# A chain of four attention layers: instruction orders placed anew, two idle products fewer, and the context rounded in two halves

## What was changed

In all four tables steps change places. At the start ScalarE's order goes from `split0.wk0 split0.wk1 split0.wk2 split0.wk3 split0.wq0 ctx0.0` to `split0.wk0 ctx0.0 split0.wk1 ...`, VectorE's from `split0.wk0 sides0.0 split0.wk1 ctx0.0` to `split0.wk0 sides0.0 ctx0.0 split0.wk1`, and TensorE's from `ctx0.0 marks0.0 k0.0 k0.1 k0.2` to `ctx0.0 k0.0 k0.1 marks0.0 k0.2`; the other moves lie in all four layers, most of them by a few places. Each of two runs of two idle products becomes one. The context is rounded and subtracted half by half (each half has 128 of its 256 features), and the first product of `k0.0` waits for each half pass by pass. In all context products the second and third pass change places.

```diff
 TENSOR_ORDER = """
-ctx0.0 marks0.0 k0.0 k0.1 k0.2 m0.0 k0.3 m0.1 m0.2 m0.3 m0.4 m0.5 m0.6 m0.7 v0.0 scores0.0 v0.1 scores0.1 v0.2 v0.3
+ctx0.0 k0.0 k0.1 marks0.0 k0.2 m0.0 k0.3 m0.1 m0.2 m0.3 m0.4 m0.5 m0.6 m0.7 v0.0 scores0.0 v0.1 scores0.1 v0.2 v0.3
...
 SCALAR_ORDER = """
-split0.wk0 split0.wk1 split0.wk2 split0.wk3 split0.wq0 ctx0.0 x0.0 x0.1 k0.0 k0.1 x0.2 split0.wq1 k0.2 m0.0 split0.wv0
+split0.wk0 ctx0.0 split0.wk1 split0.wk2 split0.wk3 split0.wq0 k0.0 k0.1 x0.0 x0.1 split0.wq1 k0.2 m0.0 k0.3 m0.1 m0.2
...
 VECTOR_ORDER = """
-split0.wk0 sides0.0 split0.wk1 ctx0.0 split0.wk2 split0.wk3 k0.0 marks0.0 k0.1 k0.2 m0.0 k0.3 m0.1 m0.2 m0.3 m0.4 m0.5
+split0.wk0 sides0.0 ctx0.0 split0.wk1 split0.wk2 split0.wk3 k0.0 marks0.0 k0.1 k0.2 m0.0 k0.3 m0.1 m0.2 m0.3 m0.4 m0.5
...
             pe.wait_ge(s_zero, 1)
-            keep_warm(2)
+            keep_warm(1)
             pe.wait_ge(s_idx, 32)
             pe.wait_ge(s_marked, 1)
             nc.tensor.matmul(ps[0:KEYS, SETUP_BANK, 0:1], before_sb, marked, start=True, stop=True)
             nc.tensor.matmul(ps[0:KEYS, SETUP_BANK, 1:2], upto_sb, marked, start=True, stop=True).then_inc(s_cum_mm, 1)
-            keep_warm(2)
+            keep_warm(1)
...
+            def wait_context(n):
+
+                if n == 0:
+                    pe.wait_ge(s_half_hi, 1)
+                elif n == 2:
+                    pe.wait_ge(s_half_lo, 1)
+                elif n == 3:
+                    pe.wait_ge(s_act, BY_ACT["ctx", 0, 0, 0])
+                elif n == 5:
+                    pe.wait_ge(s_dve, BY_DVE["ctx", 0, 0, 0])
...
-                          for kc in range(KC) for part, context in ((hi, ctx_hi), (hi, ctx_lo), (lo, ctx_hi))]
+                          for kc in range(KC) for part, context in ((hi, ctx_hi), (lo, ctx_hi), (hi, ctx_lo))]
                 for n, (part, context) in enumerate(passes):
+                    if first:
+                        wait_context(n)
...
             def turn_ctx(l, _):
                 bank = slot_banks("ctx", l, 0)
-                act.wait_ge(s_full, FULL["ctx", l, 0, 0])
-                nc.scalar.copy(ctx_hi[:], ps[:, bank:bank + 2, 0:BK]).then_inc(s_act, 1)
+                for kc in range(KC):
+                    act.wait_ge(s_full, FULL["ctx", l, 0, 0] - 1 + kc)
+                    nc.scalar.copy(ctx_hi[:, kc], ps[:, bank + kc, 0:BK]).then_inc(s_half_hi if kc == 0 else s_act, 1)
...
             def turn_ctx(l, _):
                 bank = slot_banks("ctx", l, 0)
-                dve.wait_ge(s_act, BY_ACT["ctx", l, 0, 0])
-                nc.vector.tensor_tensor(ctx_lo[:], ps[:, bank:bank + 2, 0:BK], ctx_hi[:].bitcast(F32), ALU.subtract
-                                        ).then_inc(s_dve, 1)
+                for kc in range(KC):
+                    if kc == 0:
+                        dve.wait_ge(s_half_hi, 1)
+                    else:
+                        dve.wait_ge(s_act, BY_ACT["ctx", l, 0, 0])
+                    nc.vector.tensor_tensor(ctx_lo[:, kc], ps[:, bank + kc, 0:BK], ctx_hi[:, kc].bitcast(F32), ALU.subtract
+                                            ).then_inc(s_half_lo if kc == 0 else s_dve, 1)
```

More of the change, by code:

```diff
@@ L137 @@
-out3.17 turn3.22 rows3.2 out3.18 out3.19 scores3.15 turn3.23 turn3.24 out3.20 out3.21 turn3.25 out3.22 turn3.26
-rows3.3 out3.23 turn3.27 turn3.28 turn3.29 out3.24 out3.25 turn3.30 turn3.31 out3.26 out3.27 out3.28 out3.29 out3.30
-out3.31
+ctx0.0 k0.0 k0.1 marks0.0 k0.2 m0.0 k0.3 m0.1 m0.2 m0.3 m0.4 m0.5 m0.6 m0.7 v0.0 scores0.0 v0.1 scores0.1 v0.2 v0.3
+scores0.2 vw0.0 vw0.1 scores0.3 vw0.2 others0.0 vw0.3 scores0.4 turn0.0 turn0.1 turn0.2 scores0.5 turn0.3 turn0.4
+turned0.0 k1.0 scores0.6 turn0.5 turn0.6 turn0.7 v1.0 scores0.7 turn0.8 out0.0 out0.1 out0.2 scores0.8 out0.3 turn0.9
@@ new lines @@
+turn0.10 turn0.11 scores0.9 out0.4 out0.5 out0.6 turn0.12 scores0.10 out0.7 turn0.13 turn0.14 vw1.0 scores0.11
+turn0.15 turn0.16 out0.8 turn0.17 newx0.0 out0.9 scores0.12 turn0.18 out0.10 out0.11 scores0.13 turn0.19 out0.12
+turn0.20 out0.13 out0.14 scores0.14 turn0.21 sums1.0 out0.15 turn0.22 turn0.23 scores0.15 turn0.24 turn0.25 out0.16
+out0.17 out0.18 scores1.0 turn0.26 out0.19 out0.20 scores1.1 turn0.27 out0.21 out0.22 turn0.28 turn0.29 scores1.2
+turn0.30 newx0.1 out0.23 scores1.3 turn0.31 turn1.0 sums1.1 out0.24 out0.25 scores1.4 turn1.1 out0.26 out0.27 vw1.1
@@ new lines @@
+scores1.5 turn1.2 turn1.3 out0.28 out0.29 turn1.4 scores1.6 turn1.5 out0.30 out0.31 turn1.6 scores1.7 turn1.7 newx0.2
+turn1.8 sums1.2 scores1.8 turn1.9 turn1.10 turn1.11 o1.0 o1.1 scores1.9 o1.2 turn1.12 proj1.0 turn1.13 scores1.10
+newx0.3 vw1.2 vw1.3 turn1.14 turn1.15 scores1.11 o1.3 o1.4 turn1.16 turn1.17 scores1.12 sums1.3 turn1.18 k2.0
+scores1.13 o1.5 turn1.19 turn1.20 proj1.1 turn1.21 scores1.14 turn1.22 k2.1 k2.2 scores1.15 turn1.23 k2.3 m2.0 o1.6
+m2.1 m2.2 o1.7 m2.3 m2.4 o1.8 m2.5 m2.6 m2.7 v2.0 turn1.24 scores2.0 turn1.25 v2.1 turn1.26 turn1.27 scores2.1 v2.2
@@ new lines @@
+v2.3 scores2.2 turn1.28 turn1.29 turn1.30 proj1.2 scores2.3 turn1.31 turn2.0 o1.9 o1.10 o1.11 scores2.4 turn2.1
+turn2.2 vw2.0 vw2.1 scores2.5 turn2.3 turn2.4 proj1.3 others2.0 scores2.6 turn2.5 turn2.6 vw2.2 vw2.3 turned2.0
+scores2.7 turn2.7 turn2.8 turn2.9 out2.0 out2.1 scores2.8 out2.2 out2.3 out2.4 scores2.9 turn2.10 turn2.11 out2.5
+out2.6 turn2.12 scores2.10 turn2.13 turn2.14 turn2.15 out2.7 turn2.16 scores2.11 k3.0 k3.1 scores2.12 turn2.17 out2.8
+out2.9 out2.10 out2.11 scores2.13 turn2.18 turn2.19 out2.12 out2.13 turn2.20 scores2.14 turn2.21 k3.2 k3.3 scores2.15
@@ new lines @@
+turn2.22 turn2.23 out2.14 out2.15 m3.0 m3.1 out2.16 out2.17 out2.18 m3.2 m3.3 out2.19 out2.20 m3.4 m3.5 out2.21
+out2.22 m3.6 m3.7 out2.23 turn2.24 scores3.0 turn2.25 turn2.26 v3.0 turn2.27 scores3.1 turn2.28 v3.1 v3.2 scores3.2
+turn2.29 turn2.30 v3.3 rows3.0 scores3.3 turn2.31 turn3.0 vw3.0 vw3.1 scores3.4 out2.24 turn3.1 out2.25 out2.26
+turn3.2 scores3.5 turn3.3 out2.27 out2.28 turn3.4 scores3.6 others3.0 turn3.5 out2.29 out2.30 out2.31 turned3.0
+scores3.7 turn3.6 turn3.7 out3.0 turn3.8 turn3.9 scores3.8 vw3.2 vw3.3 out3.1 scores3.9 turn3.10 turn3.11 out3.2
@@ new lines @@
+out3.3 scores3.10 turn3.12 turn3.13 out3.4 out3.5 out3.6 out3.7 rows3.1 scores3.11 turn3.14 turn3.15 out3.8 turn3.16
+turn3.17 scores3.12 out3.9 rows3.2 out3.10 out3.11 scores3.13 turn3.18 out3.12 turn3.19 out3.13 out3.14 out3.15
+scores3.14 turn3.20 turn3.21 out3.16 out3.17 out3.18 out3.19 scores3.15 turn3.22 out3.20 out3.21 out3.22 turn3.23
+turn3.24 turn3.25 out3.23 turn3.26 out3.24 out3.25 turn3.27 turn3.28 turn3.29 out3.26 rows3.3 out3.27 turn3.30
+turn3.31 out3.28 out3.29 out3.30 out3.31
@@ L162 @@
-turn3.13 turn3.14 turn3.15 turn3.16 turn3.17 rows3.1 exp3.11 exp3.12 turn3.18 turn3.19 turn3.20 exp3.13 turn3.21
-turn3.22 exp3.14 rows3.2 turn3.23 turn3.24 exp3.15 turn3.25 turn3.26 rows3.3 turn3.27 turn3.28 turn3.29 turn3.30
+split0.wk0 ctx0.0 split0.wk1 split0.wk2 split0.wk3 split0.wq0 k0.0 k0.1 x0.0 x0.1 split0.wq1 k0.2 m0.0 k0.3 m0.1 m0.2
+split0.wv0 m0.3 m0.4 m0.5 m0.6 m0.7 split0.wv1 v0.0 split0.wv2 split0.wv3 exp0.0 split1.wk0 v0.1 v0.2 exp0.1 v0.3
+vw0.0 vw0.1 exp0.2 split1.wv0 vw0.2 others0.0 vw0.3 exp0.3 x0.2 turn0.0 turn0.1 turn0.2 split2.wk0 split2.wk1 exp0.4
@@ new lines @@
+turn0.3 turn0.4 turned0.0 k1.0 turn0.5 turn0.6 turn0.7 exp0.5 split2.wk2 v1.0 exp0.6 exp0.7 x0.3 turn0.8 turn0.9
+exp0.8 turn0.10 exp0.9 turn0.11 turn0.12 turn0.13 split2.wk3 turn0.14 vw1.0 turn0.15 turn0.16 turn0.17 exp0.10 exp0.11
+newx0.0 turn0.18 turn0.19 turn0.20 exp0.12 exp0.13 turn0.21 sums1.0 turn0.22 turn0.23 turn0.24 exp0.14 exp0.15 exp1.0
+turn0.25 turn0.26 turn0.27 turn0.28 turn0.29 exp1.1 turn0.30 newx0.1 exp1.2 turn0.31 turn1.0 sums1.1 exp1.3 turn1.1
+vw1.1 exp1.4 turn1.2 turn1.3 turn1.4 exp1.5 turn1.5 turn1.6 exp1.6 turn1.7 newx0.2 turn1.8 exp1.7 sums1.2 turn1.9
@@ new lines @@
+turn1.10 turn1.11 exp1.8 o1.2 turn1.12 turn1.13 exp1.9 newx0.3 vw1.2 vw1.3 turn1.14 turn1.15 exp1.10 newx1.0
+split2.wq0 turn1.16 turn1.17 exp1.11 sums1.3 turn1.18 k2.0 o1.5 turn1.19 turn1.20 exp1.12 turn1.21 newx1.1 turn1.22
+k2.1 k2.2 exp1.13 split2.wq1 turn1.23 k2.3 m2.0 m2.1 m2.2 split2.wv0 split2.wv1 m2.3 m2.4 m2.5 m2.6 split2.wv2 m2.7
+exp1.14 turn1.24 v2.0 exp1.15 turn1.25 o1.8 v2.1 split2.wv3 turn1.26 turn1.27 exp2.0 split3.wk0 v2.2 v2.3 turn1.28
+turn1.29 exp2.1 turn1.30 newx1.2 turn1.31 turn2.0 split3.wk1 exp2.2 exp2.3 turn2.1 turn2.2 o1.11 vw2.0 vw2.1 turn2.3
@@ new lines @@
+turn2.4 exp2.4 others2.0 exp2.5 turn2.5 turn2.6 vw2.2 vw2.3 turned2.0 turn2.7 turn2.8 newx1.3 exp2.6 exp2.7 exp2.8
+turn2.9 turn2.10 turn2.11 turn2.12 turn2.13 turn2.14 exp2.9 split3.wk2 turn2.15 turn2.16 k3.0 exp2.10 k3.1 split3.wk3
+split3.wq0 split3.wq1 exp2.11 exp2.12 turn2.17 turn2.18 turn2.19 turn2.20 turn2.21 k3.2 exp2.13 k3.3 exp2.14 turn2.22
+split3.wv0 split3.wv1 turn2.23 newx2.0 m3.0 m3.1 m3.2 exp2.15 m3.3 split3.wv2 split3.wv3 m3.4 m3.5 m3.6 m3.7 turn2.24
```

(60 more changed lines are left out.)

## What the kernel has to compute

```python
q = hidden_states @ Wq
k = encoder_hidden_states @ Wk
v = encoder_hidden_states @ Wv
...
logits = jnp.einsum('bhqd,bhkd->bhqk', q, k) * scale
...
logits = logits + col_bias[None, None, :, :]     # -20 on marked keys, by a mask over the queries
probs = jax.nn.softmax(logits, axis=-1)
out = jnp.einsum('bhqk,bhkd->bhqd', probs, v)
out = out.transpose(0, 2, 1, 3).reshape(B, HW, HEADS * HEAD_DIM)
out = out @ Wo + bo
out = out + residual
```

## The kernel as it stood

| | |
|---|---|
| median of 3 runs | 415.23 us (415.23 to 415.47) |
| profiled execution, its own time | 415.44 us |
| its span in the trace | 413.7 us |
| TensorE busy (PE) | 400.4 us, 97% |
| VectorE busy (DVE) | 350.2 us, 85% |
| ScalarE busy (ACT) | 248.4 us, 60% |
| GpSimd busy (POOL) | 217.8 us, 53% |
| chain that ended last | PE 87%, DVE 5%, ACT 5%, DMA 1% |

### One profiled run, no edit

The page is one execution under the profiler, slowest core; times in us unless marked ns, Lnnn a source line. Parts: engine busy times, 40 slices in busy tenths (PEclk is TensorE's granted clock), DMA queues, the critical chain, the costliest instruction groups (busy, mean ns, idle before and its releaser), DMA issues.

```text
span 413.7 us, 7103 instructions
## 1 busy us (share of the span) xinstructions
PE 400.4 (97%) x2832; PEld 305.3 (74%) x2832; DVE 350.2 (85%) x450; ACT 248.4 (60%) x401; POOL 217.8 (53%) x177
## 2 busy tenths in 40 slices
PE   6999999999999999999999999999999999999997
PEld 3877775767665556675787867877489768999997
DVE  3568999999989999988899999988869897997850
ACT  4575783645566477677776876564546746544461
POOL 0345544796474455735764676263864145561640
PEclk9899999999999999999999999999999999999999
DMA  7231020010000000002220020101100000000000
GB/s 276 87 103 53 2 76 2 0 27 1 0 2 0 2 0 2 25 26 77 65 65 2 0 53 0 52 2 52 28 24 25 2 2 2 14 13 14 13 27 27
DMA packets 8680, 12.85 MB, mean 31 GB/s; under 512 B 942, under 2 KB 3451, under 8 KB 8648
## 3 DMA queue, kind: packets, MB, share of 16 engines
q1 hardware_dynamic: 8472, 12.02, 9.7%
q10 hardware_dynamic: 176, 0.39, 0.2%
HBM read 11.35 MB, written 1.05 MB: 30 GB/s over the span
## 4 chain that ended last, share of the span: by engine, by line
PE 87%; DVE 5%; ACT 5%; DMA 1%; SPq 1%; issue 1%; DVEq 0%
PE ps L606 20%; PE ps L657 17%; PE ps L617 16%; PE ps L483 9%; PE ps L677 9%; PE ps L585 5%; PE ps L635 2%; PE ps L561 2%; PE ps L509 2%; DVE prob L927 2%; PE ps L527 1%; DVE mx L917 1%; DMA w_sb<-in_w 1%; ACT m_hi L741 1%; PE ps L642 1%; ACT vw L764 1%
## 5 line engine op out<-in xcount | busy, mean ns | idle before, releaser
L927 DVE TENSOR_TENSOR prob<-ps,mx 128x539 f32<-128x539 f32 (+1 forms) x128 | 96.3, 795 | 7.6 <-PE ps L617 1.5
L775 ACT COPY pT<-ps 128x512 f32<-128x512 f32 x128 | 68.6, 588 | 53.7 <-PE ps L617 52.8
L917 DVE TENSOR_REDUCE mx<-ps 128x16 f32<-128x1232 f32 x64 | 92.2, 1440 | 3.8 <-PE ps L585 2.2
L934 DVE TENSOR_REDUCE tot<-prob 128x16 f32<-128x1232 f32 x64 | 91.2, 1426 | 2.4 <-ACT prob L791 2.2
L1044 POOL TENSOR_TENSOR prob<-prob,rec 128x1024 f32<-128x1024 f32 x48 | 91.7, 1911 | 0.0
L1042 POOL TENSOR_TENSOR rest<-prob,rec 128x208 f32<-128x208 f32 x48 | 26.4, 551 | 112.1 <-DVE rec L936 102.4
L657 PE MATMUL ps<-pT,vw 128*128 128x512 f32 (+1 forms) x160 | 76.1, 599 | 0.8 <-ACT pT L781 0.8
L617 PEld LDWEIGHTS ps<-vectors_sb,prob 128*128 128x128 f32 (+1 forms) x544 | 60.8, 140 | 17.4 <-issue 13.9
L617 PE MATMUL ps<-vectors_sb,prob 128*128 128x128 f32 (+1 forms) x544 | 71.5, 274 | 1.0 <-ACT vw L755 0.6
L791 ACT ACTIVATE prob<-prob 128x1232 f32<-128x1232 f32 x48 | 59.2, 1239 | 19.7 <-DVE prob L927 19.5
L606 PE MATMUL ps<-m_hi,xT_hi 128*128 128x512 f32 x144 | 56.4, 391 | 1.1 <-DVE prob L927 1.0
(11 more groups left out here) (113 smaller groups left out, 584.0 us busy)
## 6 DMA issues: line engine op xcount, KB each, us to landing
w_sb<-in_w SPq DMA_DIRECT2D x36, 256.0 KB, 2.6
xT<-in_x SPq DMA_DIRECT2D x4, 256.0 KB, 5.5
out_x<-out_sb SPq DMA_DIRECT2D x7, 128.0 KB, 1.8
ctx_sb<-in_ctx ACTq DMA_DIRECT2D x1, 308.0 KB
w_sb<-in_w SPq DMA_DIRECT2D x2, 128.0 KB, 2.1
vectors_sb<-in_vectors SPq DMA_DIRECT2D x1, 205.5 KB, 4.5
out_x<-out_sb SPq DMA_DIRECT2D x2, 64.0 KB, 1.5
pT<-in_ranks ACTq DMA_DIRECT2D x1, 70.1 KB
```

What stands on the lines that cost most here:

```text
L775: last = nc.scalar.copy(to[:, 4 * i:4 * i + 4], ps[:, bank + i].rearrange("p (c n) -> p c n", n=P))
L917: nc.vector.tensor_reduce(mx[:, t % RING], by_heads, AX.X, ALU.max).then_inc(s_max, 1)
L927: nc.vector.tensor_tensor(by_head(prob[:, t % RING])[:, heads], by_heads[:, heads], mx[:, t % RING, heads].unsqueeze(2).to_broadcast([P, n ...
L934: nc.vector.tensor_reduce(tot[:, t % RING], by_head(prob[:, t % RING]), AX.X, ALU.add).then_inc(s_sum, 1)
```

## Timing with the edit

The kernel now needs 0.58% less time.

| | before | with the change |
|---|---|---|
| median of 5 runs | 415.23 us | 412.52 us (411.51 to 413.39) |
| ratio to before, 95% interval | | 0.9942 (0.9922 to 0.9963) |
| profiled execution, its own time | 415.44 us | 412.52 us |
| its span | 413.7 us | 410.6 us |
| TensorE busy | 400.4 us | 399.9 us |

A forecast was written before the change was run, and what follows sets the result against it. TensorE was taken to set the time over most of the span, but to be held at the start. 415.2 - 3.6 (earlier key products) + 0.3 (new order elsewhere) gave about 411.9 us, 8 times in 10 between 409.6 and 414.2.

The forecast's parts named there:

- The main cause: Opening: ScalarE rounded five weight pieces ahead of the context, so the first key product waited 2.66 us, starting at 11.31.
- earlier work at the start pulls in the rest: Whole span: TensorE, busy for 97%, sets the time, so work that starts earlier pulls in most of what follows.
- The start of the key products: Opening on TensorE: first key product at about 7.7 us, 3.6 earlier; if the context lands late, 8.6 and 2.7 earlier.
- the slow first products come again, shifted: First key products on TensorE: their slow pace probably recurs at the earlier start; no size of its own given.
- The 0.3 us lost to the new places elsewhere: Steps moved outside the opening: the new order works on little idle time, counted as 0.3 us of loss.
- The way to a slower kernel, stalls by VectorE in the middle: 180 to 220 us: VectorE stalls add three TensorE idle stretches like the 1.56 us, about 416.6 us; slower given 0.08.

## Afterwards

### Why the prediction was right, and where it was mis-sized

It forecast 411.9 us, 3.3 less; measured were 412.52 and 2.7 less. The main cause is the one it named: in the kernel before, the rounding of the context stood behind five weight pieces in ScalarE's order, and the key products, with everything after them, waited for a weight load that landed at 9.12 us; in that wait of 2.66 us TensorE also fell to its lower clock. With the context ahead of four of the pieces, the passes of the chain start at 9.22 us instead of 11.31, and the first scores at 25.19 instead of 28.00, while the rest of the span hardly moves (385.7 and 385.4 us). It is shown from three sides. With the context moved ahead and nothing else, the kernel took 412.99 us, ratio 0.9968 (0.9949 to 0.9986). With the opening alone, that is the context's new place and halves, the marks behind the first key products, two idle products fewer and the key copies ahead of `x`, it took 412.44 us, 0.9949 (0.9928 to 0.9970). With all other moves and the old opening it took 413.88 us, 0.9990 (0.9972 to 1.0008). So the context's place gives over half of the opening's gain by the ratios, and how the rest is shared is open.

ScalarE did not go round a step that waited: with the opening moved but the key copies still behind `x` in its order, finished key products lay until `x` had landed at 11.53 us. The Trainium skill's page "TensorE: Matmul & The Clock Gate" (section "Architectural detail: the array is 16× 32×32, not 1× 128×128") says that ScalarE and VectorE work strictly first in, first out; this trace agrees.

- **That earlier work at the start pulls in the rest held.** The 2.8 us at the first scores arrived whole at the end, with TensorE busy for 97% of the span.
- **The start of the key products was mis-sized.** Forecast was 7.7 us, 3.6 earlier, from transposes at 5.9 that take 0.70 us and an idle product of 1.07 behind them. Measured were transposes at 6.19 that take 1.23 us and an idle product of 2.00, from 7.22 to 9.22, since the forecast's durations held for TensorE at its higher pace, and with two idle products fewer it was still at the lower one. So the passes went on from 9.22: 2.1 us earlier in the chain.
- **That the slow first products come again, shifted, was half right.** In the profiled execution some 7 passes ran 0.26 us apart in place of 13; in a second profiled execution of the change, none behind the first. So pace gave back 0.73 us that the forecast had not counted.
- **The 0.3 us lost to the new places elsewhere was wrong in sign.** Behind the first scores the four traces with the new places took 385.1 to 385.5 us, five with the old ones 385.7 to 385.8: a gain of 0.2 to 0.7. The times agree: with the new places but the old opening, the six executions with a granted clock of 1.0 took 412.82 to 413.27 us, the 18 such executions of the kernel before 413.49 to 413.90.
- **The way to a slower kernel, stalls by VectorE in the middle, did not come:** TensorE is busy for 38.33 us between 180 and 220, after 38.44.
- **What the forecast did not see:** the size depends on the executions of the kernel before. In 26 of 59 of them TensorE's mean granted clock is 0.996, which is what about 3.3 us at the lower pace make of it (an estimate: 413.7 x 0.004 x 2), and the median 415.31 us; in the other 33 it is 1.0 and 413.65. The first comparison (before at 415.23 us) was mostly with the former kind, by its times and by the 0.996 of its profiled execution. The 11 executions of the change have a median of 411.77 us, so it gains 1.9 us on the one kind and 3.5 on the other. That the wait ahead of the key products makes the difference is shown: with idle products put into it, none of 12 executions has 0.996 and the kernel takes 413.80 us, though the first key product starts at 11.37 us as before.

That the total came so near is partly luck. The start was placed 1.5 us too early; the pace (0.73) and the new places (0.3 gained where 0.3 was counted as lost) made up most of that, and against the quicker executions of before the gain would have been 1.9 us, not 3.3.

How much the halves give by themselves was not run. From two traces, an estimate for the halves, the moved marks and the moved key copies together is 0.8 us: the first scores start 17.6 us after the first transpose with the context alone moved (7.95 to 25.52), and 16.8 with the whole change and four idle products (7.62 to 24.43). The two idle products left out gave nothing that can be seen: with them put back the kernel took 411.64 us, without them 411.70.

### What to carry to other kernels

In an engine that works in order, look for a step whose input is ready early but which stands behind others that wait for a load; moving it held up nothing here, but look at the next such place too, since the gain of this one was held up by a second (key copies behind `x`) until that moved as well: 413.94 us with the opening alone, 412.44 with the key copies moved too. When a term of a sum is a TensorE duration near the start of a kernel, ask at which of its two paces it was taken, and whether the change leaves that pace as it is. Where a kernel's times fall into two groups, compare the granted clocks before comparing medians, and compare executions of the same clock: here a gain of 0.6 us from the new places was hidden in medians that mixed the groups.

### What the runs showed of the hardware

- The same instructions in the same order come to TensorE's higher pace at different times. With four idle products at the start, the first two took 3.55 us in one execution and 3.78 in four others, and the next two 1.96, 2.05, 2.31, 2.64 and 3.01. The Trainium skill says on the page "TensorE: Matmul & The Clock Gate" (section "Part 1: The HAM clock gate (the "warmup" mystery)") that the slow state is the default and that the number of slow products differs from run to run with the phase at the start; these numbers agree that it differs, and what sets it no run here shows.
- TensorE can lose the higher pace in a wait of 2.66 us: it had been busy for 6.57 of the first 8 us, and behind the wait the granted clock reads 0.50 (12.5 to 13.5 us), 13 passes were 0.26 us apart, and the 36 passes took 6.86 us instead of 5.32. In the trace with the new places and the old opening, which has no fall, the wait was 0.89 us, since the idle products ran slowly for longer and the transposes started at 8.32 us and not at 6.86; whether every fall goes with a long wait is not shown.
- The granted clock in the table of stretches does not show the slow passes ahead of the first rise: with the change it reads 1.00 from 8 to 20 us, while the passes from 9.27 to 10.56 were 0.26 us apart, the same as in the stretch of before that reads 0.86. At the start of a kernel, the distance between equal products tells the pace.
